# Constant matmuls on TensorE around the first row transposes and in the first four slots; the second bias is split eight slots later

### Which function is being tuned?

```python
x = x + gat(layernorm(x), adj, W, att_src, att_dst)
x = x + moe(layernorm(x), gate_w, gate_b, W1, b1, W2, b2)

def gat(x, adj, W, att_src, att_dst):
    h = einsum('blc,oc->blo', x, W) as 4 heads of 32
    e = leaky_relu(sum(h * att_src) + sum(h * att_dst)^T, 0.2)
    e = where(adj, e, float_min)
    return softmax(e) @ h                  # per graph and head

def moe(xf, gate_w, gate_b, W1, b1, W2, b2):
    probs = softmax(xf @ gate_w + gate_b)
    keep the two largest of 8 as weights we
    return sum_e we[:, e] * (gelu(xf @ W1[e] + b1[e]) @ W2[e] + b2[e])
```

### Which lines change?

PE gets six matmuls on `ones` (512 columns each, into bank 7) before and six after the transposes of the first group's rows, and three in each of the slots 0 to 3. DVE calls `once` in slot 10 instead of slot 2. `spin` and the rest are as before.

```diff
@@ PE, at_slot
                 if (q := group(S, -2)) is not None:
+                    if q == 0:
+                        spin(6, seven[:])
                     row_unit(q)
+                    if q == 0:
+                        spin(6, seven[:])
+                if 0 <= S < 4:
+                    spin(3, seven[:])
                 if (q := group(S, 13)) is not None:
@@ DVE, at_slot
                 if S == -9:
                     take_centred()
-                if S == 2:
+                if S == 10:
                     once()
```

### What does the profiler show before the change?

The page is one execution under the profiler, slowest core; times in us unless marked ns, Lnnn a source line. Parts: engine busy times, 40 slices in busy tenths (PEclk is TensorE's granted clock), DMA queues, the critical chain, the costliest instruction groups (busy, mean ns, idle before and its releaser), DMA issues.

```text
span 447.8 us, 12967 instructions
## 1 busy us (share of the span) xinstructions
PE 379.0 (85%) x3163; PEld 332.5 (74%) x3191; DVE 331.9 (74%) x1774; ACT 295.6 (66%) x874; POOL 256.3 (57%) x311
## 2 busy tenths in 40 slices
PE   6689888889888888988765588788899999999994
PEld 3458777778777676877663268788799999999993
DVE  4365999999999999989867737676666666665552
ACT  1379888888888889888821035565667766776552
POOL 3211335665665566555566567776777777643543
PEclk9558999999999999999988869999999999999999
DMA  7811112222112200000001112221121121101110
GB/s 238 255 61 54 42 54 76 80 70 79 50 51 75 81 28 16 28 27 30 24 31 34 40 53 62 62 62 46 58 59 55 55 59 56 51 31 33 33 36 25
DMA packets 17351, 26.43 MB, mean 59 GB/s; under 512 B 5632, under 2 KB 10112, under 8 KB 17280
## 3 DMA queue, kind: packets, MB, share of 16 engines
q0 software_dynamic: 6144, 13.64, 9.9%
q1 hardware_dynamic: 10704, 11.82, 8.4%
q10 hardware_dynamic: 432, 0.13, 0.1%
HBM read 16.67 MB, written 8.91 MB: 57 GB/s over the span
## 4 chain that ended last, share of the span: by engine, by line
DVE 36%; PE 33%; issue 16%; POOL 7%; ACT 4%; DMA 2%; SPq 1%; POOLq 0%; DVEq 0%; ACTq 0%
PE bank L756 11%; PE bank L767 9%; DVE z L858 8%; POOL out L441 7%; DVE bn L824 4%; PE bank L661 2%; PE bank L646 2%; DVE cols L873 2%; ACT gT L559 2%; DVE outn L934 1%; PE bank L768 1%; PE bank L628 1%; PE bank L616 1%; PE bank L747 1%; DVE rden L929 1%
## 5 line engine op out<-in xcount | busy, mean ns | idle before, releaser
L559 ACT ACTIVATE gT<-bank,WS 128x128 f32<-128x128 f32 x310 | 96.8, 363 | 66.3 <-PE bank L756 66.1
L756 PE MATMUL bank<-x_all,WS 128*128 x620 | 102.8, 289 | 11.9 <-issue 6.1
L1177 DVE SCALAR_TENSOR_TENSOR XR<-bank,XR 128x128 f32 x155 | 54.4, 351 | 63.7 <-PE bank L768 57.4
L756 PEld LDWEIGHTS bank<-x_all,WS 128*128 128x128 f32 x620 | 82.7, 194 | 18.4 <-issue 13.2
L767 PE MATMUL bank<-experts,gT 128*128 x620 | 95.8, 278 | 0.0
L441 POOL DMA_INDIRECT out<-XR x64 | 63.0, 984 | 42.2 <-DVE XR L1177 33.6
L767 PEld LDWEIGHTS bank<-experts,gT 128*128 128x128 f32 x620 | 83.0, 195 | 0.0
L486 ACT ACTIVATE p<-z,nmax 128x128 f32<-128x128 f32 x256 | 81.6, 403 | 1.0 <-PE bank L628 1.0
L383 POOL DMA_INDIRECT rows_by_pair<-R,slot_i x64 | 65.3, 1020 | 16.7 <-issue 14.2
L432 POOL DMA_INDIRECT XR<-rows_by_pair,row_at x64 | 61.6, 962 | 22.7 <-issue 15.5
L646 PE MATMUL bank<-h,pT 128*128 128x132 f32 (+2 forms) x512 | 69.6, 280 | 0.0
(11 more groups left out here) (139 smaller groups left out, 574.5 us busy)
## 6 DMA issues: line engine op xcount, KB each, us to landing
x_all<-in_x SPq DMA_DIRECT2D x16, 256.0 KB, 2.7
xT<-in_xT SPq DMA_DIRECT2D x16, 256.0 KB, 3.2
experts<-in_w SPq DMA_DIRECT2D x2, 1024.0 KB, 8.6
adj_all<-in_adj SPq DMA_DIRECT2D x16, 64.0 KB, 2.9
rows_by_pair<-R,slot_i POOLq DMA_INDIRECT x64, 2.3
XR<-rows_by_pair,row_at POOLq DMA_INDIRECT x64, 2.5
out<-XR POOLq DMA_INDIRECT x64, 2.3
experts<-b_parts SPq DMA_DIRECT2D x24, 0.2 KB
```

The costliest lines, as they stand in the source:

```text
L559: last = act.activation(gT[u % RING][:, i, :], up_ps[u % UPS][:, i * P:(i + 1) * P], ACT.Gelu, bias=WS[u % RING][:, B1C + i:B1C + i + 1])
L756: last = mm(up_ps[u % UPS][:, i * P:(i + 1) * P], WS[u % RING][:, i * P:(i + 1) * P], tile, start=True, stop=True)
L1177: stt(total, down_ps[u % RING][:, 0:P], weight, total, ALU.mult, ALU.add).then_inc(combined, 1)
```

### How fast was the old version?

| | before |
|---|---|
| median of 3 runs | 449.42 us (449.41 to 450.23) |
| profiled execution, its own time | 449.57 us |
| its span in the profile | 447.8 us |
| PE busy | 379.0 us, 85% of the span |
| PEld busy | 332.5 us, 74% |
| DVE busy | 331.9 us, 74% |
| ACT busy | 295.6 us, 66% |
| POOL busy | 256.3 us, 57% |

### What did the forecast say?

TensorE at its lower clock was taken to bound the kernel from 12 to 36 us. 6.9 - 0.4 - 1.3 - 1.0 - 0.3 = 3.9 us gained, 449.4 - 3.9 = 445.5 us, range 443.0 to 449.5.

### Did it help?

Change in run time: -0.72%.

The kernel after the change takes 445.74 us in the median of 14 runs (443.86 to 451.01), against 449.39 us before (446.18 to 451.01, 14 runs). The medians differ by 3.65 us. The ratio is 0.9928, with an interval of 0.9904 to 0.9952: about 3.2 us gained, 2.2 to 4.3 by the interval. One run of the kernel after, of 451.01 us and at a mean granted clock of 0.956, is over 1.5% above the fastest and is not in the ratio.

A forecast was written before the change was run, and what follows sets the result against it.

The forecast's parts named there:

- a clock that holds gives back 6.9 us: Between 12 and 36 us: 2.4 instead of 1.2 GHz on PE's matmuls gives back at most 6.9 us.
- 13.7 us of matmuls on the chain: Five groups of PE matmul lines, 60.8% of the chain of waits in the 22.6 us at the low clock.
- the fillers in the wait for cols hide: First six fillers, 1.3 us at the high clock, fit into the 2.08 us PE waited for cols.
- of the fillers behind the row transposes 0.4 us stay on the path: Second six fillers go into PE's 0.88 us wait for rows; about 0.4 us stay on the path.
- of those in the slots 1.3 us stay: Twelve fillers in the four slots cost 2.6 us; half falls into waits, so 1.3 us stays.
- 1.0 us is lost as ScalarE and VectorE become the limit: In part of the second group of heads, with faster matmuls, ACT (exp and relu) and DVE limit: 1.0 us off.
- the later split costs 0.3 us net: Seven small bias operations, about 1.1 us, move to a slot with DVE busy, hardly hidden there: 0.3 us off.
- what is saved carries to the end: What is saved at the start carries to the end, as later groups run at DVE's pace.
- the prediction's own way to the other side: Clock falls anyway, around 8 to 13 us or in first slots; some 4 us on path, about 452.5 us; slower 0.15.

### Why the time fell as forecast, and what of the sum was off

The change makes the kernel faster by about 3.2 us (ratio 0.9928, interval 0.9904 to 0.9952) because TensorE keeps its 2.4 GHz from 12 to 37 us, where it had worked at 1.2 GHz. Between the first and the third group's copy of rows, a step that VectorE works once for each group behind the row transposes, the profiles show 17.95 us instead of 22.54. This cause was shown by parts: the filler matmuls (the `spin` calls of the diff) alone take 445.5 us, and the later split of the bias alone 450.05, the same as before within its interval. Where only half of the fillers are in, the low clock is shorter but not gone, and the time lies between (447.4 and 448.3 us). The Trainium skill, "TensorE: Matmul & The Clock Gate", Part 1, says that the throttled clock is the default and that "activity releases the throttle"; the traces of the two kernels agree: from 12 to 16 us granted 1.00 with PE busy 3.21 of 4 us, 0.61 with 1.18.

The forecast was 445.5 us, from 6.9 us won by the clock less 0.4 + 1.3 us of fillers, 1.0 us for the other engines and 0.3 us for the later split. Point by point:

- That the low clock bounds this stretch and a clock that holds gives back 6.9 us: right as the cause and as an upper bound, too large as a term. The sum took it that all of 13.7 us of matmuls on the chain halve, as a 512-column matmul does. The groups of short ones do not: four score matmuls go from 0.54 to 0.32 us, eight row transposes from 1.05 to 0.62. With the high-clock times of the same groups the 13.7 us become about 7.9, an estimate: 5.8 us won.
- That the fillers in the wait for cols hide: right in the profile after, where 0.79 us of that wait remained. It is not sure in every execution. Where the fillers come too late, the clock falls ahead of them: in one of the four profiles with these fillers it fell at 10.9 us, the first filler ran at 13.2 us, six of them took 2.56 us of the chain, and the clock was back at 17.7 us. This is the prediction's own way to the other side; the third copy of rows came 2.9 us later than in the profile after, and 0.96 us of that is the later gate bias. The two kernels are not the same, as this one has fillers in the tail too, but up to there they do not differ.
- That of the fillers behind the row transposes 0.4 us stay on the path: right. The chain shows 1.29 us of them, but they stand in place of a wait for the copy of rows. From the transposes to the next mask matmul it is 1.30 us after and 0.85 before, so 0.45 us are added.
- That of those in the slots 1.3 us stay: too large. Two bunches of three are on the chain with 0.65 us each. One of them fills another wait for a copy of rows (0.84 us after, 0.81 before) and adds nothing; the other adds its 0.65 us. All fillers together add 1.1 us, not 1.7.
- That 1.0 us is lost as ScalarE and VectorE become the limit: they do in places, but no such loss is seen by the third copy of rows. The clock gives about 5.4 us between the first and the third copy (5.8 less 0.43 for the first row transposes, which come ahead of it), the fillers take 1.1, and 4.6 us were won: 0.3 us more than these two terms make. In this, VectorE cost 0.7 us at the end: the third row transposes led by 6.2 us (37.25 to 31.07), the copy behind them by 5.45, as VectorE was not free.
- That the later split costs 0.3 us net: not refuted, not shown. With it, the thirteen groups from the third copy to the last take 168.97 us, with the early split and the same fillers 168.71, but that stretch scatters from 168.71 to 169.36 us over eight profiles. The measured times do not resolve it either.
- That what is saved carries to the end: right for the attention groups, by the same eight profiles. It does not hold to the end of the pair of profiles, where the lead fell from 5.55 to 3.4 us. That the change does this is not shown: with the split alone, whose early clock is low as before, the part behind the last copy took 242.7 us, with the change 243.0, and in the profile before 240.9, the shortest of the six kernels without fillers there. In that part the granted clock falls in other places from run to run (0.95 and 0.51 from 220 to 225 us). With fillers that hold it there, the part took 240.5 us with the change and 239.7 us without.

So the cause and the signs were right, and that 445.5 us lies so near 445.74 is in part luck: the terms were off in both directions. The clock gave about 1.1 us less than the sum took, and the fillers and the other engines cost about 1.9 us less. What was lost behind the last copy was not in the sum. The lead of 5.55 us at the last copy is 0.45 us of earlier inputs (the products behind the gate bias start at 8.12 instead of 8.57 us), 5.0 us from there to the third copy, and 0.1 us behind it. The profile of the kernel before was also one with a late recovery of the clock. From these products to the third copy it took 29.27 us, two other profiles without early fillers took 28.69 and 28.06, and two with all of them and an unbroken clock 24.27 and 24.26. That is 3.8 to 5.0 us won at the third copy, against 2.2 to 4.3 us in the measured time.

Open stays whether the last attention slots take back a part of the gain in the mean. With fillers holding the clock there, the kernels with and without the change took 444.09 and 446.35 us; 2.3 us apart, with runs spread over 4.4 and 2.5 us, this does not decide between a gain of 5 us and one of 3.7 us.

### What carries over to other kernels?

Where a clock has dropped at a wait and stays low over a chain that TensorE bounds, fill both the wait in which it drops and the sparse slots behind it: here the twelve fillers around the first rows alone took 447.4 us, the twelve in the slots alone 448.3, both together 445.5. Price a filler by what it adds to the distance between two useful matmuls, not by its share of the chain: 24 x 0.22 = 5.3 us were issued, 2.6 us lay on the chain, and 1.1 us were added, as the rest stood where TensorE would have waited for a copy. Price the gain by the measured times of the same groups at the high clock, since groups of short matmuls do not halve. Look at the last instruction of each stage in several runs before a lost gain is given a cause, as one profile of each kernel would have told a story of a loss in the tail. A piece of other work that is moved in the same change should be timed by itself: here its own effect was too small to resolve.

### What did the runs show of the hardware?

The granted clock fell although TensorE had never stopped for long. With fillers around the first rows only it fell at 20.6 us, after TensorE had been busy 0.95 of 2 us from 18 to 20 us, and none of its waits from 8 us to there was longer than 0.87 us. It also came back late: in the kernel before, TensorE was busy all of the time from 28 to 36 us, at 1.2 GHz, and the clock rose at 36.8 us.

The same instructions met the clock at different points. Without early fillers it fell at 12.9 us in one profile and came back at 36.8; in another, of the same instructions up to there, it fell at 11.6 and came back at 32.0, and the stretch from first to third copy took 21.33 us instead of 22.54. The Trainium skill, "TensorE: Matmul & The Clock Gate", Part 1, calls the number of slow matmuls at a kernel's start "run-variable"; these traces show the same of a later fall and rise.

The time at which the gate bias lands moves the start of the pipeline, but does not by itself tell when the clock falls: it landed after 3.71, 4.30, 4.36, 4.45 and 4.88 us in five profiles, and the clock fell at 11.6, 10.9, 12.9, 12.3 and 10.9 us.
